# Moving the two softmax divisions of an attention block from VectorE to GpSimd, and the transpose behind them five steps later

**Profile.** One profiled execution on the slowest core, in us unless ns is written; L12 is line 12 of the kernel. 1 busy time (PEld: TensorE's weight loads), 2 busy tenths in 40 slices (PEclk: granted clock), 3 DMA queues, 4 the chain that ended last, 5 costly groups with the idle time before them and its releaser, 6 DMA issues.

```text
span 1320.3 us, 53972 instructions
## 1 busy us (share of the span) xinstructions
PE 1190.2 (90%) x21394; PEld 738.9 (56%) x21394; DVE 1101.2 (83%) x3027; ACT 952.6 (72%) x2482; POOL 605.6 (46%) x592
## 2 busy tenths in 40 slices
PE   7479999999999999999999999999999845899996
PEld 3334545555454545454555555464544325899996
DVE  8388898989899999999898989999999634677774
ACT  5326888878787878787877878786877733667774
POOL 2152335555463736454545455363612223556665
PEclk9678999999999999999999999999999977999998
DMA  7234142341505050515233341505050323333331
GB/s 183 62 57 96 44 67 70 70 96 44 117 18 119 15 119 15 120 42 93 66 68 86 54 114 26 119 15 119 15 120 11 117 69 111 97 90 101 104 105 47
DMA packets 79582, 102.42 MB, mean 78 GB/s; under 512 B 15964, under 2 KB 73171, under 8 KB 78910
## 3 DMA queue, kind: packets, MB, share of 16 engines
q1 hardware_dynamic: 70192, 78.62, 26.3%
q0 software_dynamic: 8416, 20.22, 5.8%
q10 hardware_dynamic: 762, 0.55, 0.1%
HBM read 60.90 MB, written 39.00 MB: 76 GB/s over the span
## 4 chain that ended last, share of the span: by engine, by line
PE 58%; DVE 29%; issue 3%; DMA 2%; POOL 2%; ACT 1%; SPq 0%; another core or an unknown queue 0%; POOLq 0%; DVEq 0%; ACTq 0%
PE psum L1116 31%; DVE half_max L981 20%; PE psum L1181 12%; PE psum L1252 6%; PE psum L1262 6%; PE psum L1121 2%; DVE stats L830 1%; POOL out_dram L633 1%; DVE merged_t L884 1%; DVE by_tok L863 1%; DVE rows L960 1%; DVE rows L903 1%; ACT arena L721 1%; PE psum L1243 1%; DVE arena L875 1%
## 5 line engine op out<-in xcount | busy, mean ns | idle before, releaser
L981 DVE TENSOR_REDUCE half_max<-psum 128x1 f32<-128x373 f32 x1536 | 766.8, 533 | 78.2 <-PE psum L1116 67.1
L721 ACT ACTIVATE arena<-psum 128x373 f32<-128x373 f32 (+1 forms) x1536 | 651.9, 490 | 179.0 <-PE psum L1116 171.4
L1116 PE MATMUL psum<-k_rows,arena 96*32 96x373 bf16 x6144 | 526.1, 330 | 43.6 <-DVE half_max L981 23.7
L1116 PE MATMUL psum<-arena,k_rows 98*32 98x373 bf16 x6144 | 515.7, 325 | 14.3 <-ACT arena L721 8.6
L1116 PEld LDWEIGHTS psum<-k_rows,arena 96*32 96x32 bf16 x6144 | 180.3, 96 | 270.2 <-DVE half_max L981 162.1
L1181 PE MATMUL psum<-arena,values 128*32 128x373 f32 (+1 forms) x3072 | 314.1, 478 | 4.4 <-ACT arena L721 2.3
L1116 PEld LDWEIGHTS psum<-arena,k_rows 98*32 98x32 bf16 x6144 | 179.5, 96 | 130.9 <-ACT arena L721 52.8
L580 POOL DMA_INDIRECT routed_rows_dram<-rows,pos_i x96 | 97.8, 1018 | 201.6 <-PE psum L1116 97.2
L633 POOL DMA_INDIRECT out_dram<-arena,slot_id x102 | 119.2, 1169 | 93.2 <-issue 48.5
L1181 PEld LDWEIGHTS psum<-arena,values 128*32 128x32 f32 (+1 forms) x3072 | 98.1, 111 | 33.6 <-issue 6.4
L592 POOL TENSOR_TENSOR rstd<-var_eps,minus_half 128x6 f32<-128x6 f32 x16 | 21.7, 1353 | 193.7 <-DVE var_eps L838 193.7
(11 more groups left out here) (176 smaller groups left out, 1392.9 us busy)
## 6 DMA issues: line engine op xcount, KB each, us to landing
arena<-q_parts_dram SPq DMA_DIRECT2D x192, 93.2 KB
k_rows<-k_parts_dram SPq DMA_DIRECT2D x192, 93.2 KB
arena<-routed_rows_dram SPq DMA_DIRECT2D x102, 130.0 KB
q_parts_dram<-q_part SPq DMA_DIRECT2D x48, 186.5 KB
k_parts_dram<-k_part SPq DMA_DIRECT2D x48, 186.5 KB, 2.0
arena<-in_x_t_dram SPq DMA_DIRECT2D x3, 703.1 KB, 14.3
seq<-in_w_dram SPq DMA_DIRECT2D x1, 2048.0 KB, 8.8
seq<-in_w_dram SPq DMA_DIRECT2D x8, 256.0 KB, 8.0
```

Of the source, the lines that this page charges most:

```text
L721: nc.scalar.activation(probs[0:kn(kt), G % N_P, j, :], st_bank[s % N_ST][0:kn(kt), 0:HALF], ACT.Exp).then_inc(s_exp, 1)
L981: nc.vector.tensor_reduce(half_max[:, m:m + 1], mx_bank[m % N_MX][:, 0:HALF], AX.X, ALU.max)\
L1116: last = nc.tensor.matmul(dst[n:n + m], weights[:, n:n + m], moving, start=start, stop=stop)
```

**Timings so far.**

| what | value |
| --- | --- |
| time, median of 3 | 1319.53 us |
| profiled execution, its span | 1320.3 us |
| TensorE matmul busy | 1190.2 us (90%) |
| VectorE busy | 1101.2 us (83%) |
| ScalarE busy | 952.6 us (72%) |
| GpSimd busy | 605.6 us (46%) |
| chain that ended last | TensorE 58%, VectorE 29%, issue 3%, DMA 2%, GpSimd 2% |
| product `normalise` on VectorE (L875), 32 of them | 544 / 556 / 947 ns (min / median / max) |
| cast of the token ids on VectorE (L960), 16 of them | 162 / 1092 / 1096 ns |
| cast in the maxima on VectorE (L853), 32 of them | 164 / 172 / 273 ns |

**Task.**

```python
scores = jnp.einsum('bhqd,bhkd->bhqk', qp, kp) * scale
probs = jax.nn.softmax(scores, axis=-1)
attn = jnp.einsum('bhqk,bhkd->bhqd', probs, vp)
merged = attn.transpose(0, 2, 1, 3).reshape(b, s, h * dh)
return merged @ Wo.T + bo
```

**Change tried.** Both products move from VectorE's program to GpSimd's. That of the first four heads stands behind the two splits of the same body, that of the second four heads behind the row transfers at the beginning of the next body. A new semaphore `s_mult` counts them. `turn_back` moves from steps 16 and 19 to 21 and 24 and waits for `s_mult`; the counts of `s_turn` shrink from ten to eight per sequence.

```diff
-    T_AT, INV_AT, MULT_AT, BACK_AT = (54, 57, 5, 8), (60, 11), (62, 13), (16, 19)
+    T_AT, INV_AT, BACK_AT = (54, 57, 5, 8), (60, 11), (21, 24)
...
+            def normalise(r, g):
+
+                pool.wait_ge(s_turn, r * TURNS + 3 * g + 3)
+                nc.gpsimd.tensor_tensor(
+                    merged.rearrange("p (n c) -> p n c", c=QUAD)[:, :, DH * g:DH * (g + 1)],
+                    by_tok[:, g, :].rearrange("p (n c) -> p n c", c=QUAD)[:, :, 0:DH],
+                    r_den[:, g, :].unsqueeze(2).to_broadcast([128, LP // QUAD, DH]), ALU.mult).then_inc(s_mult, 1)
+
             def body(i, par):
                 if live(i, -2):
                     scatter(i, i - 2)
+                if live(i, -1):
+                    normalise(i - 1, 1)
...
                     split(pool, nc.gpsimd, s_apart_p, i, "Q")
                     split(pool, nc.gpsimd, s_apart_p, i, "K")
+                if live(i, 0):
+                    normalise(i, 0)
...
             def turn(r, g, k):
...
                 dve.wait_ge(s_o, r * 4 + 2 * (g + 1))
+                if r > 0:
+                    dve.wait_ge(s_mult, (r - 1) * 2 + g + 1)
...
-            def normalise(r, g):
-
-                dve.wait_ge(s_turn, r * TURNS + 4 * g + 3)
-                nc.vector.tensor_tensor(
...
             def turn_back(r, k):
 
-                dve.wait_ge(s_turn, r * TURNS + 8)
+                dve.wait_ge(s_mult, r * 2 + 2)
...
-                            if s == MULT_AT[g]:
-                                normalise(i + ahead, g)
```

More of the change, by code:

```diff
@@ L250, in audio_tower @@
         s_turn = sem("s_turn")
+        s_mult = sem("s_mult")
         s_rt = sem("s_rt")
@@ L352, in audio_tower @@
         TABLES = 11
-        TURNS = 10
+        TURNS = 8
         def later(s, n, r, k):
@@ L728, in body @@
                             if p % 2 == 0:
-                                wait(act, s_turn, (b - 1) * TURNS + 2 * p + 2 if b > 0 else 0)
+                                wait(act, s_turn, (b - 1) * TURNS + (5 if p else 2) if b > 0 else 0)
                             nc.scalar.copy(o_un[:, p // 2, p % 2 * HALF:(p % 2 + 1) * HALF], o_bank[:, 0:HALF])\
@@ L866, in inverse @@
             def inverse(r, g):
-                dve.wait_ge(s_turn, r * TURNS + 4 * g + 2)
+                dve.wait_ge(s_turn, r * TURNS + 3 * g + 2)
                 nc.vector.reciprocal(r_den[:, g, :], by_tok[:, g, :].rearrange("p (n c) -> p n c", c=QUAD)[:, :, DH])\
                   .then_inc(s_turn, 1)
-            def normalise(r, g):
-                dve.wait_ge(s_turn, r * TURNS + 4 * g + 3)
-                nc.vector.tensor_tensor(
-                    merged.rearrange("p (n c) -> p n c", c=QUAD)[:, :, DH * g:DH * (g + 1)],
-                    by_tok[:, g, :].rearrange("p (n c) -> p n c", c=QUAD)[:, :, 0:DH],
-                    r_den[:, g, :].unsqueeze(2).to_broadcast([128, LP // QUAD, DH]), ALU.mult).then_inc(s_turn, 1)
             def turn_back(r, k):
-                dve.wait_ge(s_turn, r * TURNS + 8)
+                dve.wait_ge(s_mult, r * 2 + 2)
                 first = LP // 2 * k
@@ L1147, in task @@
                 elif name == "PROJ":
-                    pe.wait_ge(s_turn, (i - 1) * TURNS + 9 + part)
+                    pe.wait_ge(s_turn, (i - 1) * TURNS + 7 + part)
                     for n in range(3):
```

**Outcome.** The kernel needs nearly the same time, 0.35% more.

With the change the kernel took 1324.74 us (median of 10 runs, 1320.11 to 1327.35); the kernel before took 1318.37 us beside it (10 runs, 1317.37 to 1321.19). The ratio is 1.0035 with a 95% interval of 1.0024 to 1.0047: slower by 4.6 us if the ratio is put on 1318.37 us. The profiled execution has a span of 1324.1 us, against 1320.3.

A forecast was written before the change was run, and what follows sets the result against it. TensorE and VectorE were taken to set the pace by turns in a 96-step body of about 61.5 us. -0.6 + 0.4 + 0.6 = +0.4 us, 15 to 16 times, plus 0.5 us once, about +6: 1325 us, range 1313 to 1332.

The forecast's parts named there:

- the two for the products: Per body, taking two products off VectorE: 0.6 us gained at step 62, nothing at step 13.
- the two for the losses: Per body: 0.4 us lost by moving the turn back, about 0.6 us by a cast held up by GpSimd's product.
- the turn back's new place: Steps 21 and 24, beside layer-norm statistics: idle time left behind, two 0.49 us transposes added to a full stretch; 0.4 us lost.
- The product at step 62: Took 0.71 us on VectorE, 0.63 us of it on the chain that ended last; 0.6 us gained per body.
- The product at step 13: Worth nothing off VectorE, which two reductions later idled 0.85 us waiting for TensorE.
- The cast behind the splits: GpSimd's product after the splits holds up VectorE's token-id cast or the next one; about 0.6 us lost per body.
- At the end, once: A single loss of 0.5 us at the end of the program, added to the per-body sum.
- The forecast's other way: Cast slips in between and turn back fits: only 0.6 us gain remains, sixteen times, 1311 us; no separate chance given.

**Why the forecast was right, and which of its terms were off.**

The forecast was 1325 us, against 1324.74 measured, and the change was slower by 0.35%. The sign and the total came out; of the terms, the two for the products were right or nearly so, and the two for the losses were mis-sized in opposite directions, so that the total was right in part by luck. Below, a body is the work on one sequence, 96 steps with one reduction on VectorE in each; times between steps are medians over 11 bodies in the middle of one profiled execution, from the ends of these reductions.

**The main cause is the turn back's new place.** With nothing changed but the two transposes moved from steps 16 and 19 to 21 and 24, products still on VectorE, the kernel took 1326.47 us against 1320.27 for the kernel before beside it (ratio 1.0045). The forecast said that the transposes leave idle time behind and add to a stretch in which VectorE has no slack, and that is what the trace shows: VectorE waits 0.26 and 0.27 us for TensorE between steps 16 and 21, where it did not wait before, and the two transposes of 0.49 us then lengthen steps 21 to 27 by 0.92 us, nearly their whole time. The size was off: I counted 0.4 us a body, and with the move alone a body took 0.63 us more (0.49 us by the mean). Steps 9 to 21 gave back only 0.24 us when 0.98 us of transposes left them, because TensorE sets the pace there.

**The product at step 62 was worth nearly what was counted.** I forecast 0.6 us gained from a 0.63 us piece of the chain; steps 60 to 63 became 0.48 us shorter. The rest was lost to the small VectorE operation that followed the product: it took 0.19 to 0.20 us before and 0.35 to 0.36 us without the product ahead of it, in all 13 bodies with splits, since it then began 0.15 us into a normalisation on GpSimd, as the product had done. With this product alone on GpSimd, and the turn back in its old place, the kernel took 1313.99 us against 1320.27 (ratio 0.9961): the change contained a gain, and the rest of it lost more.

**The product at step 13 was worth nothing, as forecast.** Two reductions after it VectorE had idled 0.85 us for TensorE; after the change it idled 1.02 us in that place, so time taken off ahead of that wait became more waiting. From step 9 to 27 a body takes 12.07 us with the whole change and 12.09 us with the turn back moved alone. No run took this product off VectorE with nothing else changed, so that it is worth nothing is read from these numbers and not shown by itself.

**The cast behind the splits was over-sized.** I counted 0.6 us for short casts (type conversions) on VectorE held up by GpSimd's first product, which follows the splits of the queries and keys. The cast of the token ids in fact slipped in between the last split and the product: it ended at 587.19 us, 0.03 us behind the split, and so took 0.88 us in place of 1.09, because VectorE reached it 0.2 us later against the splits. The next cast, in the maxima, was caught: 0.43 us against 0.17, ending 0.03 us behind the product. With the product put ahead of the splits, and nothing else changed, that cast fell to 0.17 us, the body became 0.25 us shorter and the kernel took 1321.7 us. So the term is 0.25 us, not 0.6. The Trainium skill (SBUF — State Buffer, "Who interferes with whom") says that GpSimd and VectorE share a pair of ports, that a cast or copy in a two-port mode takes it, and that whichever starts second waits for the whole instruction of the first; the traces agree for these casts, whose ends lie 0.03 to 0.04 us behind the end of a two-input GpSimd operation; for one-input operations they do not, as the last section shows.

**At the end, once:** the last turn back waited 0.95 us from the end of the reciprocals, for GpSimd's product, where with VectorE's own product that stretch had taken 0.64 us: 0.3 us, not the 0.5 us that was counted.

In sum I had -0.6 + 0.4 + 0.6 = +0.4 us a body. By the runs it is about -0.5 for the first product, +0.6 for the move and +0.25 for the cast, near +0.4: the total was right because a loss taken too small and one taken too large made up for each other. The parts run alone do not add up so well in the time: +5.9 us for the move and -5.1 us for the first product, its cast included, against +4.6 us for the whole. In steps 9 to 21 the move alone saved 0.24 us, the first product alone 0.20 and both in the whole change only 0.26, near 0.2 us a body that is won once and not twice; why is open. Over 16 bodies the 0.44 us would be 7.0 us; the time rose by 4.6 us, nearer to the mean of 0.34 us a body. The forecast's other way, that the cast slips in between and the turn back fits, came half true for the cast, and not at all for the turn back. The time given for it was added up wrongly, too: 0.6 us sixteen times from 1319.5 is 1309.9 us, not 1311.

Nor could the turn back have stayed where it was without a loss. With both products on GpSimd and the turn back at steps 16 and 19, the first transpose waited for GpSimd in 15 of the 16 sequences, by 0.50 to 0.60 us in twelve of them and by 10.6 us in all, and the kernel took 1328.65 us. That kernel differs from the one with the first product alone on GpSimd (1313.99 us) only by the second product, which thus cost 14.7 us there; with the turn back moved as well it is about 10.7 us (1324.74 us, run in another series). The second product had nothing to give, and it is what made the turn back wait or move.

**What to carry to other kernels.**

When an operation leaves a busy engine, ask at each place separately what ends the engine's next wait: a product that stood on the chain gave back 0.48 us, an equal one that stood ahead of a wait gave nothing, and it drew two transposes into a place where they cost 0.63 us. An engine that shares its pace with another has no balance over the body, only in each stretch: here 0.24 of 0.98 us came back where the work was taken out and the other engine leads, and 0.92 of 0.98 us was paid where it was put in and VectorE leads. When work goes to GpSimd, look at which short casts and copies of VectorE fall into its time; a place in GpSimd's own waiting time, away from them, did not hold them up here.

**What the runs showed of the hardware.**

- A cast of 24 or 6 elements per partition on VectorE that starts while a two-input operation of GpSimd runs ends with it: 13 casts of the token ids took 1.09 us before, each ending 0.03 us behind the last split, and 0.16 us in the three bodies without splits.
- One-input GpSimd operations act otherwise. Before the change the cast in the maxima at step 35 began 0.04 us after the recorded start of a one-input operation of 0.81 us in 12 bodies, and took 0.17 to 0.18 us in all of them. After the change it began 0.04 to 0.06 us after one in 13 bodies; it took 0.17 to 0.18 us in ten and 0.42 to 0.43 us in three, but still ended 0.32 us ahead of that operation's end. VectorE's product with two inputs, started 0.13 to 0.15 us into such an operation, took 0.70 to 0.72 us in all 13 bodies with splits before, against 0.55 us at the other place; the small two-input operation that has its place after the change took 0.35 to 0.36 us in place of 0.19 to 0.20. An estimate from these: all three are as long as if VectorE had been held up to about 0.31 us behind the operation's recorded start (the slow casts end 0.48 us behind it and need 0.17; the products end 0.86 us behind it and need 0.55; the small operations 0.50 us and need 0.19), not to its end.
- A GpSimd operation that follows another without a gap does not shut a waiting cast out: after the change the token ids' cast ended 0.03 us behind the split, and the product, recorded from 587.13 us, then ran at its usual 0.84 us.
- GpSimd took 0.84 us for a product of 384 columns that took VectorE 0.56 us.
